# Routing by token group: first group's slots and scatter in the output stage, second group's beside the first shared tiles

**Trace summary.** How to read it: one execution, slowest core, us unless ns; L and a number is a source line. 1 busy time by engine, 2 the same in 40 slices (tenths; PEclk the granted TensorE clock), 3 DMA queues, 4 the chain that set the end, 5 groups by cost and what they waited for, 6 DMA issues and landing times. The chain is left out here.

```text
span 1748.8 us, 27506 instructions
## 1 busy us (share of the span) xinstructions
PE 1495.9 (86%) x8921; PEld 996.0 (57%) x8921; DVE 1013.9 (58%) x1799; ACT 744.0 (43%) x1770; POOL 336.1 (19%) x402
## 2 busy tenths in 40 slices
PE   6999999999996585299999999995968858999993
PEld 5677777777765342134444434442326747888882
DVE  6546445455442478286767757763505555657876
ACT  3512421421410343026676656663754423455643
POOL 3100100100101244300000000000005647504336
PEclk9999999999988788569999999997988969999997
DMA  4000100100101375542343433464025503535424
GB/s 135 25 25 1 48 24 0 48 24 0 49 1 50 94 251 213 127 100 63 82 92 73 100 74 74 94 217 112 16 81 185 182 23 121 172 104 158 151 89 137
DMA packets 119410, 157.95 MB, mean 90 GB/s; under 512 B 14336, under 2 KB 92544, under 8 KB 116224
## 3 DMA queue, kind: packets, MB, share of 16 engines
q1 hardware_dynamic: 113152, 139.67, 27.7%
q0 software_dynamic: 6144, 16.79, 3.1%
HBM read 89.97 MB, written 66.06 MB: 89 GB/s over the span
## 5 line engine op out<-in xcount | busy, mean ns | idle before, releaser
L1042 DVE TENSOR_REDUCE sm_mx<-sm_psMax 128x2 f32<-128x1024 f32 (+3 forms) x384 | 354.1, 954 | 200.3 <-PE sm_psMax L1132 115.9
L1095 ACT ACTIVATE sm_pt<-sm_psS 128x512 f32<-128x512 f32 (+3 forms) x768 | 327.9, 494 | 190.9 <-PE sm_psS L1186 149.4
L1129 PE MATMUL sm_psMax<-sm_ks,sm_qs 96*128 96x512 bf16 (+3 forms) x768 | 218.2, 348 | 49.5 <-DMA sm_vp<-v_rows 44.0
L1183 PE MATMUL sm_psS<-sm_qs,sm_ks 99*128 99x512 bf16 (+3 forms) x768 | 216.0, 334 | 28.2 <-DMA sm_qs<-sm_mt 21.2
L1183 PEld LDWEIGHTS sm_psS<-sm_qs,sm_ks 99*128 99x128 bf16 x768 | 69.4, 98 | 200.6 <-ACT sm_pt L1095 131.8
L1169 PE MATMUL psO<-sm_pt,sm_vp 128*32 128x512 f32 (+3 forms) x1536 | 163.9, 499 | 3.0 <-ACT sm_yb L1081 2.1
L1129 PEld LDWEIGHTS sm_psMax<-sm_ks,sm_qs 96*128 96x128 bf16 x768 | 73.4, 102 | 107.6 <-issue 50.3
L513 PE MATMUL psX<-kx,qf 128*128 128x256 f32 x512 | 116.4, 390 | 0.0
L461 PE MATMUL psX<-xs,kf 128*128 128x257 f32 x512 | 115.9, 380 | 0.0
L513 PEld LDWEIGHTS psX<-kx,qf 128*128 128x128 f32 x512 | 100.2, 196 | 15.1
L1132 PE MATMUL sm_psMax<-sm_mask,sm_ident 128*128 128x128 bf16 x512 | 108.1, 230 | 0.0
(11 more groups left out here) (254 smaller groups left out, 2847.5 us busy)
## 6 DMA issues: line engine op xcount, KB each, us to landing
x_slots<-sm_clear SPq DMA_DIRECT2D x2, 4864.0 KB, 21.5
ex_xg<-x_slots SPq DMA_DIRECT2D x76, 128.0 KB, 2.1
y_slots<-ex_y_rows SPq DMA_DIRECT2D x76, 128.0 KB, 1.7
v_rows<-lp_vs SPq DMA_DIRECT2D x4, 2048.0 KB, 9.5
sm_vp<-v_rows SPq DMA_DIRECT2D x16, 512.0 KB
y_cols<-sm_yb SPq DMA_DIRECT2D x32, 256.0 KB, 2.3
rt_yT<-y_cols SPq DMA_DIRECT2D x8, 1024.0 KB, 6.7
k_parts<-lp_part SPq DMA_DIRECT2D x24, 256.0 KB, 2.4
```

The lines of the kernel that those rows point to most:

```text
L1042: dve.tensor_reduce(mx[par][:, part, i, 2 * jj:2 * jj + 2], psA[u % 2][:, :, 0:w], AX.X, ALU.max).then_inc(max_used, 1)
L1095: nc.scalar.activation(pt[k % 3][:, j, 0:n], psB[(k * GH + j) % 3][:, 0:n], ACT.Exp).then_inc(e_ready, 1)
L1129: last = pe.matmul(psA[u % 2][:, a, 0:w], q[0:QK_ROWS, j, i * P:(i + 1) * P], kk[0:QK_ROWS, j, part * HALF:part * HALF + w], start=True, s ...
L1183: done = pe.matmul(psB[(k * GH + j) % 3][:, 0:n], ks[g][:, j, i * P:(i + 1) * P], qs[g][:, j, q0:q0 + n], start=True, stop=not diagonal)
```

**Timings so far.**

| | us |
|---|---|
| median of 3 runs | 1750.95 |
| range of the runs | 1748.74 to 1754.82 |
| profiled execution, its own time | 1750.52 |
| span of its trace | 1748.8 |

**Reference program.**

```python
x = x + y @ W_o                            # output stage
xt = rmsnorm(x, w_ln2)
shared = silu(xt @ Wg_s) * (xt @ Wu_s) @ Wd_s
probs = sigmoid(xt @ W_router + routing_bias)    # 7 experts
scores, idx = top_k(probs, 2)
scores = scores / sum(scores)
combined = sum over the two chosen experts e of
           scores_e * (silu(xt @ Wg_r[e]) * (xt @ Wu_r[e])) @ Wd_r[e]
x = x + shared + combined
```

**Change tried.** Routing moves into a helper, `routing(...)`, whose pieces are called for one group of columns at a time. For group 0, its logits being complete after block 3, choice and counts follow block 4's norm on VectorE, slots and tile map follow block 5's, and the 32 scatter issues stand on GpSimd behind the weight splits of blocks 6 and 7, sixteen at each. For group 1 the pieces stand between the operations of the first shared tiles of `experts`, and its scatter follows at the start of GpSimd's stream there. The pieces are the operations of before on half the columns. x1 is loaded straight into `acc`, without waiting for the block before, and the tile `x1b` is gone. In `experts`, `psD` is one PSUM bank instead of two, the other being used for ranks.

```diff
 # output_and_router, sync
-                if t + 1 < NBLK:
-                    sp.wait_ge(sum_ready, t + 1)
-                    sp.dma_start(x1b[:], rows(x1, t + 1)).then_inc(x1_in, DMA)
+                if 1 <= t and t + 1 < NBLK:
+                    sp.wait_ge(x1_in[(t + 1) % 2], (t + 1) // 2 * DMA)
+                    sp.dma_start(acc[:, (t + 1) * TT:(t + 2) * TT, :], rows(x1, t + 1)).then_inc(x1_in[(t + 1) % 2], DMA)
 # output_and_router, gpsimd, in the loop over blocks t
                 split(t)
+                if t >= NBLK - 2:
+                    at = (t - NBLK + 2) * (EARLY_COLS // 2)
+                    route.scatter(pool, 0, at, at + EARLY_COLS // 2)
 # output_and_router, scalar
+                if t == ROUTE_AT:
+                    route.shares(act, 0)
                 second(t, t * 4 + (2 if last else 4))
-                if t < NBLK - 1:
-                    high(t)
-            act.wait_ge(l_used, NBLK)
-            nc.scalar.activation(prob, logit[:], ACT.Sigmoid).then_inc(p_ready, 1)
-            high(NE - 1)
+                high(t)
 # output_and_router, vector (ROUTE_AT is 4)
                 norm(t)
+                if t == ROUTE_AT:
+                    route.top_first(dve, 0)
+                    route.top_second(dve, 0)
+                    route.counts(dve, 0)
+                if t == ROUTE_AT + 1:
+                    route.bases(dve, 0, psR)
+                    route.slots(dve, 0)
+                    route.tile_map(dve, 0, psR)
             logits(NBLK - 1)
-            dve.wait_ge(p_ready, 1)
...
-            then(dve.tensor_scalar(tile_e[:], tile_f, float(ER - 1), None, ALU.min))
 # output_and_router, tensor
                     router(t - 1, False)
+                if t == ROUTE_AT + 1:
+                    route.ranks(pe, 0, psR)
 # experts, gpsimd
-            for g, (lo, hi) in enumerate(GROUP_COLS):
-                for s in range(lo, hi):
-                    for k in range(TOPK):
-                        pool.indirect_dma_start(slots[g], bass.IndirectOffsetOnAxis(ap=idx[:, k, s:s + 1], axis=0),
-                                                xn_all[:, s, :], None).then_inc(scattered[g], DMA)
+            route.scatter(pool, 1, *GROUP_COLS[1])
 # experts, scalar
+            route.shares(act, 1)
             x_high(0)
 # experts, vector, in the loop over steps k
+                if k == 0:
+                    route.top_first(dve, 1)
+                elif k == 1:
+                    route.top_second(dve, 1)
+                elif k == 2:
+                    route.counts(dve, 1)
+                elif k == 4:
+                    route.bases(dve, 1, psR)
+                elif k == 5:
+                    route.slots(dve, 1)
+                elif k == 6:
+                    route.tile_map(dve, 1, psR)
                 if k in finish_at:
 # experts, tensor
-                if n >= 2:
-                    pe.wait_ge(d_used, n - 1)
+                if n >= 1:
+                    pe.wait_ge(d_used, n)
...
                     down(k - 2)
+                if k == 3:
+                    route.ranks(pe, 1, psR)
 # in routing(...)
+    def scatter(pool, g, first, last):
+        lo, hi = GROUP_COLS[g]
+        if first == lo:
+            pool.wait_ge(idx_ready, g + 1)
+        for s in range(first, last):
+            for k in range(TOPK):
+                pool.indirect_dma_start(slots_dram[g], bass.IndirectOffsetOnAxis(ap=idx[:, k, s:s + 1], axis=0),
+                                        xn_all[:, s, :], None).then_inc(scattered[g], DMA)
```

More of the change, by code:

```diff
@@ L10 @@
+from collections import namedtuple
 from contextlib import ExitStack
@@ L1220, with routing, sb, sem @@
 ROUND = float(1 << 23)
+EARLY_COLS = GROUP_COLS[0][1]
+ROUTE_AT = EARLY_COLS // TT
 U32, I32 = mybir.dt.uint32, mybir.dt.int32
+Routing = namedtuple("Routing", "constants shares top_first top_second counts ranks bases slots tile_map l_used scattered scatter")
+def routing(nc, ctx, logit, xn_all, sw, idx, tile_e, slots_dram):
+    def sb(name, shape, dt=F32):
+        return ctx.enter_context(nc.sbuf_tensor("ro_" + name, shape, dt))
+    def sem(name):
+        return ctx.enter_context(nc.semaphore("ro_" + name))
+    GC = max(hi - lo for lo, hi in GROUP_COLS)
+    GT = max(GROUP_TILES)
+    rank = sb("rank", [P, GC, ER])
+    prob, tie, hot1, hot2 = (sb(n, [P, GC, ER]) for n in ("prob", "tie", "hot1", "hot2"))
+    top1, top2, pick, total = (sb(n, [P, GC]) for n in ("top1", "top2", "pick", "total"))
+    both = sb("both", [P, GC, ER], BF16)
+    count = sb("count", [P, ER], BF16)
+    n_tiles, base, ends = (sb(n, [P, ER]) for n in ("n_tiles", "base", "ends"))
+    lower, below = sb("lower", [P, ER, ER]), sb("below", [P, ER, ER])
+    slot = sb("slot", [P, TOPK, GC])
+    past, tile_f = sb("past", [1, GT, ER]), sb("tile_f", [1, GT])
+    tri, ones = sb("tri", [P, P], BF16), sb("ones", [P, P], BF16)
+    const_ready, p_ready, chain, map_ready, rank_ready, idx_ready = (sem(n) for n in (
+        "const_ready", "prob_ready", "step", "map_ready", "rank_ready", "idx_ready"))
+    l_used = sem("logits_ready")
+    scattered = [sem(f"scattered{g}") for g in range(NG2)]
+    steps = [0]
+    def then(dve, ins):
+        steps[0] += 1
+        ins.then_inc(chain, 1)
+        dve.wait_ge(chain, steps[0])
+    def cols(g):
+        lo, hi = GROUP_COLS[g]
+        return slice(lo, hi), hi - lo
+    def wide(v, n):
+        return v[:, 0:n].unsqueeze(2).broadcast_to([P, n, ER])
+    def constants(pool):
+        for e in range(ER):
+            pool.memset(rank[:, :, e], float(ER - e)).then_inc(const_ready, 1)
+        pool.memset(tri[:], 1.0).then_inc(const_ready, 1)
+        pool.memset(ones[:], 1.0).then_inc(const_ready, 1)
+        pool.memset(below[:], 1.0).then_inc(const_ready, 1)
+        pool.wait_ge(const_ready, 3 + ER)
+        pool.affine_select(out=tri[:], in_=tri[:], compare_op=ALU.is_gt, fill=0.0, base=0,
+                           pattern=[[1, P]], channel_multiplier=-1).then_inc(const_ready, 1)
+        pool.affine_select(out=below[:], in_=below[:], compare_op=ALU.is_gt, fill=0.0, base=0,
+                           pattern=[[1, ER], [-1, ER]], channel_multiplier=0).then_inc(const_ready, 1)
+    def shares(act, g):
+        s, n = cols(g)
+        act.wait_ge(l_used, GROUP_COLS[g][1] // TT)
+        if g >= 1:
+            act.wait_ge(idx_ready, g)
+        nc.scalar.activation(prob[:, 0:n, :], logit[:, s, :], ACT.Sigmoid).then_inc(p_ready, 1)
+    def best(dve, n, top, hot):
+        then(dve, dve.tensor_reduce(top[:, 0:n], prob[:, 0:n, :], AX.X, ALU.max))
+        then(dve, dve.tensor_tensor(tie[:, 0:n, :], prob[:, 0:n, :], wide(top, n), ALU.is_equal))
+        then(dve, dve.tensor_tensor(tie[:, 0:n, :], tie[:, 0:n, :], rank[:, 0:n, :], ALU.mult))
+        then(dve, dve.tensor_reduce(pick[:, 0:n], tie[:, 0:n, :], AX.X, ALU.max))
+        then(dve, dve.tensor_tensor(hot[:, 0:n, :], tie[:, 0:n, :], wide(pick, n), ALU.is_equal))
+    def top_first(dve, g):
+        s, n = cols(g)
+        if g == 0:
+            dve.wait_ge(const_ready, 5 + ER)
+        dve.wait_ge(p_ready, g + 1)
+        best(dve, n, top1, hot1)
+        then(dve, dve.scalar_tensor_tensor(prob[:, 0:n, :], hot1[:, 0:n, :], -2.0, prob[:, 0:n, :], ALU.mult, ALU.add))
+    def top_second(dve, g):
+        s, n = cols(g)
+        best(dve, n, top2, hot2)
+    def counts(dve, g):
+        s, n = cols(g)
+        then(dve, dve.tensor_tensor(both[:, 0:n, :], hot1[:, 0:n, :], hot2[:, 0:n, :], ALU.add))
+        then(dve, dve.tensor_reduce(n_tiles[:], both[:, 0:n, :].rearrange("p s e -> p e s"), AX.X, ALU.add))
+        then(dve, dve.tensor_tensor(total[:, 0:n], top1[:, 0:n], top2[:, 0:n], ALU.add))
+        dve.tensor_copy(count[:], n_tiles[:]).then_inc(map_ready, 1)
+        then(dve, dve.reciprocal(total[:, 0:n], total[:, 0:n]))
+        dve.tensor_tensor(sw[:, 0, s], top1[:, 0:n], total[:, 0:n], ALU.mult)
+        then(dve, dve.tensor_tensor(sw[:, 1, s], top2[:, 0:n], total[:, 0:n], ALU.mult))
+    def ranks(pe, g, psR):
+        s, n = cols(g)
+        if g == 0:
+            pe.wait_ge(const_ready, 5 + ER)
+        pe.wait_ge(map_ready, g + 1)
+        pe.matmul(psR[:, 384:384 + GT], ones[:], tri[:, 0:GT], start=True, stop=True, skip_group_check=True)
+        pe.matmul(psR[:, 256:256 + ER], ones[:], count[:], start=True, stop=True, skip_group_check=True)
+        pe.matmul(psR[:, 0:n * ER], tri[:], both[:, 0:n, :].rearrange("p s e -> p (s e)"), start=True, stop=False,
+                  skip_group_check=True)
+        for i in range(n - 1):
+            m = n - 1 - i
+            last = pe.matmul(psR[:, (i + 1) * ER:n * ER], ones[:], both[:, i, :].unsqueeze(1).broadcast_to([P, m, ER]),
+                             start=False, stop=i == n - 2, skip_group_check=True)
+        last.then_inc(rank_ready, 1)
+    def bases(dve, g, psR):
+        s, n = cols(g)
+        dve.wait_ge(rank_ready, g + 1)
```

(108 more changed lines are left out.)

**Estimate beforehand.** The prediction took a serial stretch between the output stage's end and the first shared tile as the bound where the change acts. Its terms: 1751 + 24.6 - 5 + 5 - 2 = 1773.5; predicted 1773 us, range 1758 to 1785.

**After the run.** Run time went up by 1.6%.

The changed kernel takes 1776.97 us as the median of 4 runs (1774.71 to 1783.22), the kernel before 1750.07 us in the same comparison: ratio 1.0157, 95% interval [1.0141, 1.0173], slower by some 27 us. The profiled execution took 1777.18 us, its trace spans 1775.4 us.

A forecast was written before the change was run, and what follows sets the result against it.

The forecast's parts named there:

- The main cause: GpSimd's queue in the output stage: 32 scatter issues, sixteen ahead of block 7's norm, each sixteen delaying what follows by 20.3 us.
- The stretch from the end of block 6's weight split to the first shared tile: Output stage's end to the first shared tile: 53.6 us against 29.0 before, so +24.6 us.
- The issues: GpSimd's queue after split 6: the first group's scatter issues, one every 1.27 us, take 40.6 us.
- block 7's rms and split: On GpSimd after split 6: about 12 us, against 16.2 before, of which some 4 were a wait behind the sigmoid.
- The net of the output stage's other work: In the output stage: earlier load of x1 (-4) and first group's routing (+2) give -2 us.
- loading x1 earlier: In the output stage: the earlier load of x1, estimated to gain 4 us.
- the first group's routing: In the output stage: routing of the first group, estimated to add 2 us.
- The wait before the routed tiles: TensorE's stall before the routed tiles, waiting for the first group's 32 scatter issues: about 5 us given back.
- The second group's routing: On VectorE in six shared tiles that leave it 0.72 us idle each: 10 of the 14.61 us, adding 5 us.
- the one `psD`: Among the shared tiles: with one psD, TensorE cannot run ahead during the second group's routing; no separate size given.
- The way to the other side: In the output stage: issues cost GpSimd little or hide behind a waiting block; about 1733 us; chance of faster 0.10.

**Why the prediction was right, and which of its terms were off.**

**The main cause was as forecast.** The kernel got slower because the change puts the first group's 32 scatter issues into GpSimd's queue inside the output stage: sixteen ahead of the norm of block 7, the stage's last block, where GpSimd had been idle for only 0.37 us, and sixteen ahead of the stage's end. Each issue holds the engine's queue for 1.27 us. From the end of the weight split of block 6 to the first shared tile it took 56.4 us instead of 29.0. With all 32 issues moved behind the stage it took 12.9 us, and the kernel 1743.4 us, 0.5% less than the kernel before. With sixteen left in, behind the weight split of block 6 or behind that of block 7, it took 34.5 and 35.7 us, and the kernel 0.4% and 0.6% more than before. The forecast 1773 us stand against 1777.0 measured, 27 us slower where 22 were foretold.

The Trainium skill, "DMA: Bandwidth & Descriptors", section "SWDGE vs HWDGE vs iDMA", says that for a DMA issued from GpSimd a program on that engine computes the descriptors. The trace agrees: GpSimd is busy for 0.96 us or more in every issue.

**The stretch from the end of block 6's weight split to the first shared tile, forecast at +24.6 us, measured +27.4.** The issues took 41.6 us against 40.6 reckoned, and block 7's rms and split 10.9 against 12. What was missing is the wait of GpSimd at the end of the stage, 3.05 us, which was 0.31 us with no scatter in the stage.

**The net of the output stage's other work, forecast at -2 us, measured +5.0: this step failed, in its sign.** It set 4 us gained by loading x1 earlier against 2 us of the first group's routing, and gave no row for either. The earlier load gained nothing: with its old wait put back, blocks 0 to 4 took 52.1 us instead of 52.5, and 52.2 before the change. The load is issued earlier, but right behind those of y and of the weights, and at block 4 VectorE waits 5.30 us for it. Another 1.0 us lies ahead of block 0's sum, a stretch that took 15.3 us before and 15.6 to 17.6 in the traces of the changed kernel and its four edits; its cause stays open.

The first group's routing came with 4.0 us more in blocks 4 to 7; the forecast had 2 us for it. It stands on VectorE between one block's norm and the next block's sum. Three of its small operations ran long beside GpSimd's weight split, as these rows of the changed kernel's timelines show; the last three are the same operations later, among the shared tiles:

```profile
1375.64 2.44 POOL L1473 TENSOR_TENSOR gate_up_lo<-rt_w_raw,gate_up_hi 128x1024 fp32r<-128x1024 f32 x1 [4.34 <-ACT gate_up_hi L1517]
1378.04 1.26 POOL L1475 TENSOR_TENSOR down_parts<-rt_w_raw,down_parts 128x512 fp32r<-128x512 f32 x1
...
1392.04 2.35 POOL L1473 TENSOR_TENSOR gate_up_lo<-rt_w_raw,gate_up_hi 128x1024 fp32r<-128x1024 f32 x1 [5.08 <-ACT gate_up_hi L1517]
...
1376.26 1.85 DVE L1311 TENSOR_TENSOR ro_total<-ro_top 128x16 f32<-128x16 f32 x1
1378.14 1.19 DVE L1312 CAST ro_count<-ro_n_tiles 128x7 bf16<-128x7 f32 x1
...
1392.67 1.75 DVE L1358 TENSOR_SCALAR tile_expert<-ro_tile_f 1x38 int32<-1x38 f32 x1
...
1477.89 0.17 DVE L1311 TENSOR_TENSOR ro_total<-ro_top 128x16 f32<-128x16 f32 x1
1478.10 0.17 DVE L1312 CAST ro_count<-ro_n_tiles 128x7 bf16<-128x7 f32 x1
...
1489.90 0.17 DVE L1358 TENSOR_SCALAR tile_expert<-ro_tile_f 1x38 int32<-1x38 f32 x1
```

They took 1.85, 1.19 and 1.75 us instead of 0.17 each, 4.3 us more together, and each ended within 0.03 us of a GpSimd operation. That is as much as the whole loss of 4.0 us. The two go together in the other traces as well, whichever routing operations met the split: with the old wait for x1 back, with sixteen issues behind block 7's split, with sixteen behind block 6's, and with none in the stage, such operations ran 4.2, 4.3, 4.8 and 5.2 us longer, and blocks 4 to 7 took 3.9, 4.1, 5.4 and 6.5 us more than before the change. So the routing's own length, some 8 us of VectorE without the stretching, mostly fitted into time in which VectorE had waited (4.3 and 4.8 us ahead of the sums of blocks 5 and 6 in the kernel before). This is read from the traces; no run took the stretching away alone.

**The wait before the routed tiles, forecast as 5 us given back, was 5.66 us, and all of it went.** The last of the first group's issues ended 45 us before the first routed tile, which had no wait in front of it.

**The second group's routing, forecast at +5 us among the shared tiles, came with 2.8.** It kept VectorE for some 9 us, near the forecast 10, but its first piece ran while the first tiles were still starting up, ahead of the first down product. Of the 2.8 us, 2.6 lie in the seven intervals between the down products that follow. With the one `psD` TensorE waits for the sums, as foretold, 0.43 us at the worst place; no run tells the single `psD` from the routing.

The way to the other side that the prediction named, issues that hide behind a waiting stage, did not come about: VectorE idled for 21.65 us before block 7's norm.

The sum came within 4 us of the measured time partly by luck. The stretch cost 2.8 us more than forecast and the stage's other work 7.0 more; the time from the first shared tile on was 3.1 us shorter where no net change was forecast, and 2.6 us came off in code that is the same in both kernels.

**What to carry to other kernels.**

Work that is moved out of a gap has to be counted again in the queue where it lands: an indirect transfer issued by GpSimd holds that engine for 1.27 us in this kernel, and sixteen of them ahead of a small operation that others wait for delay all of them by 20 us. Look first at the idle time right before the operation that follows in that queue (0.37 us here), not at the engine's share of the span (19%). The gain and the loss of one change can be apart: the same change with its issues at the start of the next block of code, beside TensorE's tiles, took 1743.4 us, 0.5% less than the kernel before.

**What the runs showed of the hardware.**

Some small VectorE operations stretched until a GpSimd operation ended: the sum of two 128x16 tiles took 1.85 us beside GpSimd's difference of 128x1024 elements and 0.17 us elsewhere. Not all did: a reduction of 128x112 elements that ran beside the same GpSimd operation took 0.33 us, and 0.32 elsewhere. The Trainium skill, "SBUF — State Buffer", section "SBUF: two separate sides", tells of a pair of ports that VectorE and GpSimd share, held by one of them for a whole instruction; the trace agrees, as the stretched operations end with GpSimd's.

The wait of GpSimd at the end of a block of code with scatter issues in it grew from 0.31 us with none to 3.05 us with 32; why is open.
